# Layer norm statistics of a graph layer: per-group bn_aggr replaced by arithmetic over pairs of groups

## The chip, the cores and the metric

One core of one Trainium2 chip runs the kernel. The metric is the device time of one execution in microseconds (us), lower is better.

## The reference

```python
def _layernorm(x, axis=-1, eps=1e-05):
    m = jnp.mean(x, axis=axis, keepdims=True)
    v = jnp.var(x, axis=axis, keepdims=True)
    return (x - m) / jnp.sqrt(v + eps)
...
messages = jnp.einsum('ei,oi->eo', x[col], W) + b
out = jax.ops.segment_sum(messages * agg_weight, row, num_segments=x.shape[0])
...
x = _layernorm(x + _L0_gnn_ref(x, edge_index, W, b, agg_weight), axis=-1)
```

There are 100,000 nodes with 128 float32 features and 50,000 edges (src, dst), W is 128x128. For each edge the row x[dst] goes through W and b and is added at node src. Then every node row is normalised over its 128 features.

## The kernel before

The first 250 us sort the edges into lists (one-hot matmuls on PE, made by DVE and ACT, and scattered DMAs from POOL). The change does not touch them. The main stage follows. It walks over 196 groups of 512 nodes (group g is nodes 512g to 512g+511, as 128 partitions by 4 rows, j = 0 to 3). Four groups make a period, and a period has nine edge lists of up to 128 edges. A list is one indirect DMA on POOL (line 507, `xg<-in_x,now`), so a period has 9 gathers and the stage 441.

Every engine runs its own fixed program of rounds. `rounds` (line 326) takes a list of (step, lag): in round i, each step is issued in the order of the list for group g = i - lag. Nothing is scheduled at run time, and the engines meet through semaphores only. The steps:

- PE, round i: `aggregate(i)` (lines 663 and 669: the gathered rows times the selection tiles `sel` into a PSUM bank, and the edge counts), then `project(i-2)` (line 681, aggT times wT, and line 684, the bias by `deg`). `project(g)` waits for the copy of the sums of g (s_aggc) and for the counts of its pair g//2 (s_degc).
- ACT, round i: `keep_sums(i)` (line 1022 copies the sums to `aggT`, and for odd i line 1025 casts the counts of the pair to `deg`), `spread_of(i-3)` (line 1029, square root) and `normalise(i-4)` (line 1035, four activations 128x128 that write `y`).
- DVE, round i: `add_x(i-13)` (line 940, h = PSUM times agg_weight plus x), `select(i-7)` (line 933, one to three `sel` tiles for a group six ahead), `moments(i-13)` (line 946, four bn_stats), `invert(i-14)` (line 956, reciprocal of the root), `combine(i-13)` (line 952, four bn_aggr into `mv`), `recentre(i-14)` (line 960, shift = -mean times rstd). For g % 4 = 0, 1, 2, 3 the DVE makes 3, 1, 3, 2 selection tiles beside that group's `add_x`.
- SP: loads x eight groups ahead, and stores group g after its `normalise`.
- POOL: only the gathers, up to four periods ahead.

DVE's order and ACT's order are written out as

```python
rounds([(fetch, 0), (add_x, 13), (select, 7), (moments, 13), (invert, 14), (combine, 13),
             (recentre, 14)])
...
rounds([(keep_sums, 0), (spread_of, 3), (normalise, 4)])
```

A bn_stats result has six numbers for a row of 128: count, mean, and count times variance of its even elements, and the same three of its odd elements. bn_aggr turns them into mean and variance.

Of the kernel before, what the change touches and what calls it, by code (L numbers as in the profile page):

```python
# [16 lines left out]
def gnn_resnorm_kernel(nc, x, src, dst, W, b, agg_weight, hi_scratch, place_scratch, out, most=128):  # L17
    f32, i32 = mybir.dt.float32, mybir.dt.int32
    bf16, f16 = mybir.dt.bfloat16, mybir.dt.float16
    ALU, ACT, AX = mybir.AluOpType, mybir.ActivationFunctionType, mybir.AxisListType.X  # L20
    P = 128
    N, D = x.shape
# [39 lines left out]
    R = 8  # L62
# [6 lines left out]
    with ctx:  # L69
        def sb(name, shape, dt=f32):  # L70
            return ctx.enter_context(nc.sbuf_tensor(name, shape, dt))

        def sem(name):
            return ctx.enter_context(nc.semaphore(name))

        def at_least(eng, s, count):

            if not isinstance(count, int) or count > 0:
                eng.wait_ge(s, count)
# [13 lines left out]
        eps = sb("eps", [P, 1])  # L93
# [86 lines left out]
        h = sb("h", [P, R, 4, D])  # L180
        y = sb("y", [P, R, 4, D])
# [4 lines left out]
        aggT = sb("aggT", [P, RO, GN])  # L186
        deg = sb("deg", [P, 2, GN], bf16)
        stats = sb("stats", [P, R, 4, 6])
        mv = sb("mv", [P, R, 4, 2])
        std = sb("std", [P, R, 4])  # L190
        rstd = sb("rstd", [P, R, 4])
        shift = sb("shift", [P, R, 4])

        baw = sb("baw", [P, D])
        xg1 = sb("xg1", [P, D])
# [79 lines left out]
        s_out = sem("s_out")  # L275
        s_h = sem("s_h")
        s_stats = sem("s_stats")
        s_mv = sem("s_mv")
        s_std = sem("s_std")
        s_rstd = sem("s_rstd")  # L280
        s_y = sem("s_y")
# [44 lines left out]
        def rounds(stages):  # L326

            for i in range(GA + max(lag for _, lag in stages)):
                for stage, lag in stages:
                    g = i - lag  # L330
                    if 0 <= g < GA:
                        stage(g, g % R, g // R, g // SPAN_G, g // SPAN_G % RX, g // SPAN_G // RX)
# [358 lines left out]
        def _(dve):  # L691
# [8 lines left out]
            V = nc.vector  # L700
# [214 lines left out]
            with dve.Else():  # L915
                for period in range(RX):
                    V.tensor_copy(now[:, period].rearrange("p k w -> p (k w)"),
                                  table[:, period * LISTS:period * LISTS + LISTS].rearrange("p k w -> p (k w)")).then_inc(s_idx, 1)
                decode(head, NB)

                def fetch(g, u, n, period, m, mn):

                    if u % SPAN_G == 0 and not (g < RX * SPAN_G):
                        at_least(dve, s_agg, g - (RX - 1) * SPAN_G)
                        V.tensor_copy(now[:, m].rearrange("p k w -> p (k w)"),
                                      table[:, bass.ds(period * LISTS, LISTS)].rearrange("p k w -> p (k w)")
                                      ).then_inc(s_idx, 1)

                def select(g, u, n, period, m, mn):
                    dve.wait_ge(s_idx, period + 1)  # L930
                    at_least(dve, s_agg, g - (SPAN_G + 2))
                    for k in CLASS[u % SPAN_G]:
                        V.tensor_scalar(sel[:, m % 2, k, 0:WIDTH[k]], iota_win[:, WIN[k]:WIN[k] + WIDTH[k]],  # L933
                                        now[:, m, k, 1:2], None, ALU.is_equal).then_inc(s_sel, 1)

                def add_x(g, u, n, period, m, mn):
                    dve.wait_ge(s_out, g + 1)
                    dve.wait_ge(s_x[u], 16 * n + 16)
                    at_least(dve, s_y, 4 * g - 4 * R + 4)
                    V.scalar_tensor_tensor(h[:, u].rearrange("p j d -> p (j d)"), OUT[u % RO][:], aw[:],  # L940
                                           xt[:, u].rearrange("p j d -> p (j d)"), ALU.mult, ALU.add).then_inc(s_h, 1)

                def moments(g, u, n, period, m, mn):
                    dve.wait_ge(s_h, g + 1)
                    for j in range(4):
                        V.bn_stats(stats[:, u, j], h[:, u, j]).then_inc(s_stats, 1)  # L946

                def combine(g, u, n, period, m, mn):
                    dve.wait_ge(s_stats, 4 * g + 4)
                    dve.nop(nofuse=True)  # L950
                    for j in range(4):
                        V.bn_aggr(mv[:, u, j], stats[:, u, j]).then_inc(s_mv, 1)  # L952

                def invert(g, u, n, period, m, mn):
                    dve.wait_ge(s_std, g + 1)
                    V.reciprocal(rstd[:, u], std[:, u]).then_inc(s_rstd, 1)  # L956

                def recentre(g, u, n, period, m, mn):
                    dve.wait_ge(s_rstd, 2 * g + 1)
                    V.scalar_tensor_tensor(shift[:, u], mv[:, u, :, 0], -1.0, rstd[:, u], ALU.mult, ALU.mult  # L960
                                           ).then_inc(s_rstd, 1)

                rounds([(fetch, 0), (add_x, 13), (select, 7), (moments, 13), (invert, 14), (combine, 13),
                             (recentre, 14)])

        @block.scalar
        def _(act):
# [50 lines left out]
            with act.Else():  # L1018
                def keep_sums(g, u, n, period, m, mn):
                    act.wait_ge(s_sum, g + 1)  # L1020
                    at_least(act, s_out, g - 3)
                    nc.scalar.copy(aggT[:, u % RO], AGG[u % 2][:]).then_inc(s_aggc, 1)  # L1022
                    if u % 2:
                        act.wait_ge(s_agg, g + 1)
                        nc.scalar.copy(deg[:, g // 2 % 2], DEG[g // 2 % 2][:]).then_inc(s_degc, 1)

                def spread_of(g, u, n, period, m, mn):
                    act.wait_ge(s_mv, 4 * g + 4)
                    nc.scalar.activation(std[:, u], mv[:, u, :, 1], ACT.Sqrt, bias=eps[:]).then_inc(s_std, 1)  # L1029

                def normalise(g, u, n, period, m, mn):
                    act.wait_ge(s_rstd, 2 * g + 2)
                    at_least(act, s_st[u], 16 * n)
                    for j in range(4):
                        nc.scalar.activation(y[:, u, j], h[:, u, j], ACT.Identity, bias=shift[:, u, j:j + 1],  # L1035
                                             scale=rstd[:, u, j:j + 1]).then_inc(s_y, 1)

                rounds([(keep_sums, 0), (spread_of, 3), (normalise, 4)])


_INS = ['x', 'src', 'dst', 'L0_gnn_W', 'L0_gnn_b', 'L0_gnn_agg_weight']
# [21 lines left out]
```

## Time and profile before

| | us |
|---|---|
| median of 3 runs | 839.42 (839.25 to 842.34) |
| profiled execution | 839.92 |
| its span, first to last instruction | 838.2 |
| PE busy | 777.6 (93%) |
| DVE busy | 764.3 (91%) |
| ACT busy | 640.4 (76%) |
| POOL busy | 584.0 (70%) |
| mean granted clock of TensorE | 0.979 of full speed |

The span and the profiled execution belong to one run, and the time is 1.7 us above the span. Busy shares are means over two stages that have different limits. What one step is worth has to be read in the main stage, from the order of the instructions and from who waits for whom.

### The profile page before, as it was taken

The numbers are of one execution on the slowest core, as the hardware profiler recorded it, in microseconds if no ns is written. First come the engines' busy times: TensorE is split into PE (matmuls) and PEld (weight loads), VectorE is DVE, ScalarE is ACT, GpSimd is POOL, SyncE is SP. The second block draws the span as 40 slices with busy tenths as digits, with TensorE's granted clock in tenths as the row PEclk, the third lists the DMA queues.
The fourth block names the chain that finished last, engine by engine and source line by source line (L and its number), as shares of the span: only waits on it lengthen the run. The fifth ranks groups of instructions, "written<-read, shape, count | busy, mean of one in ns | idle before, by whom it ended". The sixth has DMA issues, their size and how long they took to land.

```text
span 838.2 us, 22501 instructions
## 1 busy us (share of the span) xinstructions
PE 777.6 (93%) x7063; PEld 649.2 (77%) x7063; DVE 764.3 (91%) x3474; ACT 640.4 (76%) x1658; POOL 584.0 (70%) x610
## 2 busy tenths in 40 slices
PE   2979999999974999999999999999999999999994
PEld 2855666666643888888898889888898988888994
DVE  6979999999975999999999999999998999999996
ACT  0045676676661888889898898898888998888897
POOL 3046777777765777777777777777777777777770
PEclk9979999999996999999999999999999999999998
DMA  3012122122104577777777777777777777777773
GB/s 87 19 51 71 60 78 78 54 77 78 53 16 143 178 219 239 239 232 239 229 240 241 239 241 226 238 238 236 233 238 231 235 245 234 233 239 235 229 240 113
DMA packets 80818, 147.63 MB, mean 176 GB/s; under 512 B 19152, under 2 KB 20188, under 8 KB 80700
## 3 DMA queue, kind: packets, MB, share of 16 engines
q1 hardware_dynamic: 62076, 117.10, 42.3%
q0 software_dynamic: 18624, 29.08, 13.8%
q8 instruction: 58, 0.95, 0.5%
q14 instruction: 60, 0.49, 0.2%
HBM read 94.19 MB, written 51.93 MB: 174 GB/s over the span
## 4 chain that ended last, share of the span: by engine, by line
POOL 51%; issue 17%; DVE 1%; PE 1%; DMA 1%; ACT 0%; POOLq 0%; ACTq 0%
POOL xg L507 50%; POOL place_scratch L470 1%; DMA xg<-in_x,now 1%; PE bank L663 0%; ACT y L1035 0%; DVE stats L946 0%; DVE h L940 0%; PE bank L681 0%; DVE mv L952 0%; POOLq L69 0%; POOLq L505 0%; PE bank L669 0%; PE bank L684 0%; ACTq L69 0%; DVE rstd L956 0%
## 5 line engine op out<-in xcount | busy, mean ns | idle before, releaser
L507 POOL DMA_INDIRECT xg<-in_x,now x441 | 426.7, 968 | 142.4 <-issue 142.4
L1035 ACT ACTIVATE y<-h,shift,rstd 128x128 f32<-128x128 f32 x784 | 320.1, 479 | 0.0
L663 PE MATMUL bank<-sel,xg 128*128 128x308 f32 (+11 forms) x1370 | 290.0, 352 | 25.7 <-DVE sel L933 14.4
L663 PEld LDWEIGHTS bank<-sel,xg 128*128 128x128 f32 x1370 | 226.7, 192 | 65.6 <-issue 16.9
L681 PE MATMUL bank<-wT,aggT 128*128 128x128 f32 x1568 | 217.8, 282 | 0.0
L681 PEld LDWEIGHTS bank<-wT,aggT 128*128 128x128 f32 x1568 | 190.1, 191 | 6.6
L470 POOL DMA_INDIRECT place_scratch<-word_col,place_row x141 | 144.4, 1024 | 55.1 <-issue 52.1
L940 DVE SCALAR_TENSOR_TENSOR h<-bank,aw,xt 128x512 f32<-128x512 f32 x196 | 146.7, 748 | 32.9 <-PE bank L684 30.2
L946 DVE BATCH_NORM_STATS2 stats<-h 128x6 f32<-128x128 f32 x784 | 169.0, 277 | 0.2
L933 DVE TENSOR_SCALAR sel<-iota_win,now 128x308 f32<-128x308 f32 (+1 forms) x441 | 150.3, 388 | 0.0
L1022 ACT COPY aggT<-bank 128x512 f32<-128x512 f32 x196 | 110.9, 566 | 28.6 <-PE bank L663 27.3
L618 PE MATMUL bank<-oh_t,oh_s 128*128 128x441 bf16 x500 | 106.9, 352 | 0.8 <-ACT oh_s L1001 0.7
L1029 ACT ACTIVATE std<-mv,eps 128x4 f32<-128x4 f32 x196 | 58.3, 298 | 55.7 <-DVE mv L952 52.6
L669 PE MATMUL bank<-sel,ones_deg 128*128 128x308 bf16 (+11 forms) x685 | 92.9, 251 | 0.0
L832 DVE TENSOR_SCALAR oh_s<-iota_nb,slot,word_col 128x128 bf16<-128x128 f16 x250 | 86.3, 345 | 0.0
L834 DVE TENSOR_SCALAR oh_t<-iota_nb,t_now 128x441 bf16<-128x441 f16 x250 | 85.8, 343 | 0.0
L1001 ACT ACTIVATE oh_s<-oh_s,ratio_col 128x128 bf16<-128x128 bf16 x250 | 81.5, 397 | 3.3 <-DVE oh_s L832 2.9
L952 DVE BATCH_NORM_AGGREGATE mv<-stats 128x2 f32<-128x6 f32 x784 | 75.1, 158 | 6.8 <-issue 1.5
L684 PE MATMUL bank<-b,deg 128*128 128x128 bf16 x784 | 75.8, 219 | 0.0
L618 PEld LDWEIGHTS bank<-oh_t,oh_s 128*128 128x128 bf16 x500 | 44.2, 98 | 34.9 <-DVE oh_t L834 4.1
L669 PEld LDWEIGHTS bank<-sel,ones_deg 128*128 128x128 bf16 x685 | 61.5, 106 | 8.3 <-issue 0.3
L684 PEld LDWEIGHTS bank<-b,deg 128*128 128x128 bf16 x784 | 60.7, 98 | 2.3
(145 smaller groups left out, 676.3 us busy)
## 6 DMA issues: line engine op xcount, KB each, us to landing
xt<-in_x SPq DMA_DIRECT2D x195, 256.0 KB
out<-y SPq DMA_DIRECT2D x195, 256.0 KB
hi_row<-hi_scratch SPq DMA_DIRECT2D x25, 512.0 KB
xg<-in_x,now POOLq DMA_INDIRECT x441, 3.7
place_scratch<-word_col,place_row POOLq DMA_INDIRECT x141
place_scratch<-scattered SPq DMA_DIRECT2D x1, 441.0 KB, 6.5
scattered<-place_scratch SPq DMA_DIRECT2D x1, 441.0 KB, 3.1
src_rows<-in_src SPq DMA_DIRECT2D x1, 192.0 KB
```

What stands on the lines that cost most here:

```text
L470: nc.gpsimd.indirect_dma_start(out=place_scratch, out_offset=bass.IndirectOffsetOnAxis(ap=place_row[:, k, i:i + 1], axis=0), in_=word_col[ ...
L507: nc.gpsimd.indirect_dma_start(out=xg[:, m, k], out_offset=None, in_=x, in_offset=bass.IndirectOffsetOnAxis(ap=now[:, m, k, 0:1], axis=0)) ...
L618: last = nc.tensor.matmul(TABLES[w][:, 0:NB], hot, oh_t[:, no % RING], start=(no == 0), stop=False, skip_group_check=True)
L663: last = nc.tensor.matmul(sums[:, nodes], xg[:, ring, k], sel[:, half, k, cols], start=(i == 0), stop=(i == len(lists) - 1), skip_group_ch ...
L669: last = nc.tensor.matmul(counts_of[:, nodes], ones_deg[:, q], selh[:, half, k, cols], start=(q == 0 and i == 0), stop=(q == 1 and i == le ...
L681: nc.tensor.matmul(OUT[u % RO][:, nodes[j]], aggT[:, u % RO, nodes[j]], wT[:], start=(j == 0), stop=False, skip_group_check=True)
L684: last = nc.tensor.matmul(OUT[u % RO][:, nodes[j]], deg[:, g // 2 % 2, nodes[j]], b3[:, q], start=False, stop=True, skip_group_check=True)
L933: V.tensor_scalar(sel[:, m % 2, k, 0:WIDTH[k]], iota_win[:, WIN[k]:WIN[k] + WIDTH[k]], now[:, m, k, 1:2], None, ALU.is_equal).then_inc(s_s ...
L940: V.scalar_tensor_tensor(h[:, u].rearrange("p j d -> p (j d)"), OUT[u % RO][:], aw[:], xt[:, u].rearrange("p j d -> p (j d)"), ALU.mult, A ...
L946: V.bn_stats(stats[:, u, j], h[:, u, j]).then_inc(s_stats, 1)
L1022: nc.scalar.copy(aggT[:, u % RO], AGG[u % 2][:]).then_inc(s_aggc, 1)
L1035: nc.scalar.activation(y[:, u, j], h[:, u, j], ACT.Identity, bias=shift[:, u, j:j + 1], scale=rstd[:, u, j:j + 1]).then_inc(s_y, 1)
```

## The change

The statistics of two groups (a pair, p = g//2, eight rows per partition) are combined at once, at the odd group of the pair. The four bn_aggr per group go. In their place stand, once per pair and on 128x8 operands: `split` (the difference of the two half means, the sum of the two half M2, the sum of the two half means), `square` (a quarter of the squared difference), `variance` (M2 sum / 128 plus that). The root, the reciprocal and the shift are also done once per pair. The lags change: `invert` and `recentre` from 14 to 15, `normalise` from 4 to 5.

```diff
--- before.py
+++ after.py
@@ -186,10 +186,14 @@
         aggT = sb("aggT", [P, RO, GN])
         deg = sb("deg", [P, 2, GN], bf16)
         stats = sb("stats", [P, R, 4, 6])
-        mv = sb("mv", [P, R, 4, 2])
-        std = sb("std", [P, R, 4])
-        rstd = sb("rstd", [P, R, 4])
-        shift = sb("shift", [P, R, 4])
+        apart = sb("apart", [P, 2, 8])
+        within = sb("within", [P, 2, 8])
+        both = sb("both", [P, 4, 8])
+        between = sb("between", [P, 2, 8])
+        var = sb("var", [P, 2, 8])
+        std = sb("std", [P, 4, 8])
+        rstd = sb("rstd", [P, 4, 8])
+        shift = sb("shift", [P, 4, 8])
 
         baw = sb("baw", [P, D])
         xg1 = sb("xg1", [P, D])
@@ -275,7 +279,9 @@
         s_out = sem("s_out")
         s_h = sem("s_h")
         s_stats = sem("s_stats")
-        s_mv = sem("s_mv")
+        s_parted = sem("s_parted")
+        s_between = sem("s_between")
+        s_var = sem("s_var")
         s_std = sem("s_std")
         s_rstd = sem("s_rstd")
         s_y = sem("s_y")
@@ -945,23 +951,47 @@
                     for j in range(4):
                         V.bn_stats(stats[:, u, j], h[:, u, j]).then_inc(s_stats, 1)
 
-                def combine(g, u, n, period, m, mn):
-                    dve.wait_ge(s_stats, 4 * g + 4)
-                    dve.nop(nofuse=True)
-                    for j in range(4):
-                        V.bn_aggr(mv[:, u, j], stats[:, u, j]).then_inc(s_mv, 1)
+                def split(g, u, n, period, m, mn):
+                    if u % 2:
+                        dve.wait_ge(s_stats, 4 * g + 4)
+                        at_least(dve, s_y, 4 * g - 28)
+                        six = stats[:, u - 1:u + 1].rearrange("p r j s -> p (r j) s")
+                        V.tensor_tensor(apart[:, g // 2 % 2], six[:, :, 1], six[:, :, 4], ALU.subtract).then_inc(s_parted, 1)
+                        V.tensor_tensor(within[:, g // 2 % 2], six[:, :, 2], six[:, :, 5], ALU.add).then_inc(s_parted, 1)
+                        V.tensor_tensor(both[:, g // 2 % 4], six[:, :, 1], six[:, :, 4], ALU.add).then_inc(s_parted, 1)
+
+                def square(g, u, n, period, m, mn):
+                    if u % 2:
+                        p = g // 2
+                        dve.wait_ge(s_parted, 3 * p + 1)
+                        V.scalar_tensor_tensor(between[:, p % 2], apart[:, p % 2], 0.25, apart[:, p % 2], ALU.mult, ALU.mult
+                                               ).then_inc(s_between, 1)
+
+                def variance(g, u, n, period, m, mn):
+                    if u % 2:
+                        p = g // 2
+                        dve.wait_ge(s_between, p + 1)
+                        dve.wait_ge(s_parted, 3 * p + 2)
+                        at_least(dve, s_std, p - 1)
+                        V.scalar_tensor_tensor(var[:, p % 2], within[:, p % 2], 1.0 / D, between[:, p % 2], ALU.mult, ALU.add
+                                               ).then_inc(s_var, 1)
 
                 def invert(g, u, n, period, m, mn):
-                    dve.wait_ge(s_std, g + 1)
-                    V.reciprocal(rstd[:, u], std[:, u]).then_inc(s_rstd, 1)
+                    if u % 2:
+                        p = g // 2
+                        dve.wait_ge(s_std, p + 1)
+                        at_least(dve, s_y, 8 * (p - 3))
+                        V.reciprocal(rstd[:, p % 4], std[:, p % 4]).then_inc(s_rstd, 1)
 
                 def recentre(g, u, n, period, m, mn):
-                    dve.wait_ge(s_rstd, 2 * g + 1)
-                    V.scalar_tensor_tensor(shift[:, u], mv[:, u, :, 0], -1.0, rstd[:, u], ALU.mult, ALU.mult
-                                           ).then_inc(s_rstd, 1)
-
-                rounds([(fetch, 0), (add_x, 13), (select, 7), (moments, 13), (invert, 14), (combine, 13),
-                             (recentre, 14)])
+                    if u % 2:
+                        p = g // 2
+                        dve.wait_ge(s_rstd, 2 * p + 1)
+                        V.scalar_tensor_tensor(shift[:, p % 4], both[:, p % 4], -0.5, rstd[:, p % 4], ALU.mult, ALU.mult
+                                               ).then_inc(s_rstd, 1)
+
+                rounds([(fetch, 0), (add_x, 13), (select, 7), (moments, 13), (split, 13), (invert, 15), (square, 13),
+                        (recentre, 15), (variance, 13)])
 
         @block.scalar
         def _(act):
@@ -1025,17 +1055,21 @@
                         nc.scalar.copy(deg[:, g // 2 % 2], DEG[g // 2 % 2][:]).then_inc(s_degc, 1)
 
                 def spread_of(g, u, n, period, m, mn):
-                    act.wait_ge(s_mv, 4 * g + 4)
-                    nc.scalar.activation(std[:, u], mv[:, u, :, 1], ACT.Sqrt, bias=eps[:]).then_inc(s_std, 1)
+                    if u % 2:
+                        p = g // 2
+                        act.wait_ge(s_var, p + 1)
+                        at_least(act, s_rstd, 2 * (p - 3) - 1)
+                        nc.scalar.activation(std[:, p % 4], var[:, p % 2], ACT.Sqrt, bias=eps[:]).then_inc(s_std, 1)
 
                 def normalise(g, u, n, period, m, mn):
-                    act.wait_ge(s_rstd, 2 * g + 2)
+                    p, half = g // 2, u % 2 * 4
+                    act.wait_ge(s_rstd, 2 * p + 2)
                     at_least(act, s_st[u], 16 * n)
                     for j in range(4):
-                        nc.scalar.activation(y[:, u, j], h[:, u, j], ACT.Identity, bias=shift[:, u, j:j + 1],
-                                             scale=rstd[:, u, j:j + 1]).then_inc(s_y, 1)
-
-                rounds([(keep_sums, 0), (spread_of, 3), (normalise, 4)])
+                        nc.scalar.activation(y[:, u, j], h[:, u, j], ACT.Identity, bias=shift[:, p % 4, half + j:half + j + 1],
+                                             scale=rstd[:, p % 4, half + j:half + j + 1]).then_inc(s_y, 1)
+
+                rounds([(keep_sums, 0), (spread_of, 3), (normalise, 5)])
 
 
 _INS = ['x', 'src', 'dst', 'L0_gnn_W', 'L0_gnn_b', 'L0_gnn_agg_weight']
```

The order of instructions on DVE, before, for one group with g % 4 = 1, from its `add_x` (h) to its neighbour's shift. Here sel, stats, mv, rstd and shift are the tiles of the steps above:

```order
L940 SCALAR_TENSOR_TENSOR h<-bank,aw,xt 128x512 [waits s_y,s_x1,s_out]
L933 TENSOR_SCALAR sel<-iota_win,now 128x307 [waits s_agg,s_idx]
L946 BN_STATS stats<-h 128x6 [waits s_h]
L946 BN_STATS stats<-h 128x6 x3
L956 RECIPROCAL rstd<-std 128x4 [waits s_std]
L952 BN_AGGR mv<-stats 128x2 [waits s_stats]
L952 BN_AGGR mv<-stats 128x2 x3
L960 SCALAR_TENSOR_TENSOR shift<-mv,rstd 128x4 [waits s_rstd]
```

After the change, a group with g % 4 = 1 and the start of the next. The reciprocal and the shift in these rows belong to the pair before:

```order
L946 SCALAR_TENSOR_TENSOR h<-bank,aw,xt 128x512 [waits s_y,s_x5,s_out]
L939 TENSOR_SCALAR sel<-iota_win,now 128x307 [waits s_agg,s_idx]
L952 BN_STATS stats<-h 128x6 [waits s_h]
L952 BN_STATS stats<-h 128x6 x3
L959 TENSOR_TENSOR apart<-stats 128x8 [waits s_y,s_stats]
L960 TENSOR_TENSOR within<-stats 128x8
L961 TENSOR_TENSOR both<-stats 128x8
L984 RECIPROCAL rstd<-std 128x8 [waits s_y,s_std]
L967 SCALAR_TENSOR_TENSOR between<-apart 128x8 [waits s_parted]
L990 SCALAR_TENSOR_TENSOR shift<-both,rstd 128x8 [waits s_rstd]
L976 SCALAR_TENSOR_TENSOR var<-within,between 128x8 [waits s_std,s_parted,s_between]
L946 SCALAR_TENSOR_TENSOR h<-bank,aw,xt 128x512 [waits s_y,s_x6,s_out]
```

What moved: the four bn_aggr are gone, seven 128x8 instructions stand behind bn_stats of an odd group, and none behind bn_stats of an even group. The shift of a pair (groups g-3 and g-2) comes behind `add_x` and bn_stats of odd group g.

The order on ACT, before, two rounds (odd, then even). aggT and deg are the copies from PSUM, std the root, y the normalised rows:

```order
L1022 COPY aggT<-bank 128x512 [waits s_out,s_sum]
L1025 CAST deg<-bank 128x512 [waits s_agg]
L1029 ACTIVATE std<-mv,eps 128x4 [waits s_mv]
L1035 ACTIVATE y<-h,shift,rstd 128x128 [waits s_st7,s_rstd]
L1035 ACTIVATE y<-h,shift,rstd 128x128 x3
L1022 COPY aggT<-bank 128x512 [waits s_out,s_sum]
L1029 ACTIVATE std<-mv,eps 128x4 [waits s_mv]
L1035 ACTIVATE y<-h,shift,rstd 128x128 [waits s_st0,s_rstd]
L1035 ACTIVATE y<-h,shift,rstd 128x128 x3
```

After the change, an odd round, an even round and the start of the next odd one:

```order
L1052 COPY aggT<-bank 128x512 [waits s_out,s_sum]
L1055 CAST deg<-bank 128x512 [waits s_agg]
L1069 ACTIVATE y<-h,shift,rstd 128x128 [waits s_st0,s_rstd]
L1069 ACTIVATE y<-h,shift,rstd 128x128 x3
L1052 COPY aggT<-bank 128x512 [waits s_out,s_sum]
L1062 ACTIVATE std<-var,eps 128x8 [waits s_rstd,s_var]
L1069 ACTIVATE y<-h,shift,rstd 128x128 [waits s_st1,s_rstd]
L1069 ACTIVATE y<-h,shift,rstd 128x128 x3
L1052 COPY aggT<-bank 128x512 [waits s_out,s_sum]
L1055 CAST deg<-bank 128x512 [waits s_agg]
L1069 ACTIVATE y<-h,shift,rstd 128x128 [waits s_st2,s_rstd]
```

What moved: the root is now in even rounds only. The four activations of an odd round belong to the even group of a pair and wait on s_rstd for that pair's shift. Behind them stand the next two copies and the next cast of the counts.

## Rows read from the trace of the kernel before

**Rows 1.** The page, part 4: the chain that ended last, its shares by engine.

```profile
POOL 51%; issue 17%; DVE 1%; PE 1%; DMA 1%; ACT 0%; POOLq 0%; ACTq 0%
```

**Rows 2.** Line 507, POOL's gathers: duration ns min/median/max, starts; then who waited.

```profile
L507 POOL DMA_INDIRECT xg<-in_x,now x441: 947/952/1132, 256.8 to 816.6; - x147
...
  PEld bank L663: 14.3, 22
  PE bank L663: 10.2, 20
```

**Rows 3.** Waits, 330 to 800 us: engine line, releaser, total us, times, longest.

```profile
ACT std L1029 <- DVE mv L952: 43.4, 112, 0.8
DVE h L940 <- PE bank L684: 18.7, 51, 1.3
...
DVE mv L952 <- issue: 1.3, 5, 0.4
```

**Rows 4.** Timeline, DVE, 616 to 622 us: start, length, instruction, idle time.

```profile
616.24 0.75 DVE L940 SCALAR_TENSOR_TENSOR h<-bank,aw,xt 128x512 f32<-128x512 f32 x1
...
619.28 0.74 DVE L940 SCALAR_TENSOR_TENSOR h<-bank,aw,xt 128x512 f32<-128x512 f32 x1
...
620.23 0.86 DVE L946 BATCH_NORM_STATS2 stats<-h 128x6 f32<-128x128 f32 x4
...
621.20 0.38 DVE L952 BATCH_NORM_AGGREGATE mv<-stats 128x2 f32<-128x6 f32 x4
```

**Rows 5.** One small instruction on DVE, by line: ns min/median/max, first and last start.

```profile
L952 DVE BATCH_NORM_AGGREGATE mv<-stats x784: 146/149/184, 274.1 to 832.3; 128x2 f32<-128x6 f32 x196
...
L956 DVE RECIPROCAL rstd<-std x196: 151/158/177, 276.4 to 832.8; 128x4 f32<-128x4 f32 x196
...
L960 DVE SCALAR_TENSOR_TENSOR shift<-mv,rstd x196: 127/130/168, 276.9 to 833.0; 128x4 f32<-128x4 f32 x196
```

**Rows 6.** Timeline, ACT, 618 to 622 us.

```profile
618.02 0.56 ACT L1022 COPY aggT<-bank 128x512 f32<-128x512 f32 x1
618.48 0.58 ACT L1025 CAST deg<-bank 128x512 bf16<-128x512 f32 x1
619.33 0.30 ACT L1029 ACTIVATE std<-mv,eps 128x4 f32<-128x4 f32 x1 [0.27 <-DVE mv L952]
619.53 1.64 ACT L1035 ACTIVATE y<-h,shift,rstd 128x128 f32<-128x128 f32 x4
621.07 0.57 ACT L1022 COPY aggT<-bank 128x512 f32<-128x512 f32 x1
621.61 0.30 ACT L1029 ACTIVATE std<-mv,eps 128x4 f32<-128x4 f32 x1
```

**Rows 7.** Timeline, PE and its weight loads, 614 to 618 us.

```profile
614.84 1.14 PE L681 MATMUL bank<-wT,aggT 128*128 128x128 f32 x8
...
617.82 1.13 PE L681 MATMUL bank<-wT,aggT 128*128 128x128 f32 x8
...
614.81 0.97 PEld L681 LDWEIGHTS bank<-wT,aggT 128*128 128x128 f32 x8
```

**Rows 8.** Timeline, add_x of groups 3, 191, 195, then the end of the stage.

```profile
280.15 0.75 DVE L940 SCALAR_TENSOR_TENSOR h<-bank,aw,xt 128x512 f32<-128x512 f32 x1
...
819.39 0.75 DVE L940 SCALAR_TENSOR_TENSOR h<-bank,aw,xt 128x512 f32<-128x512 f32 x1 [0.44 <-PE bank L684]
...
829.94 0.74 DVE L940 SCALAR_TENSOR_TENSOR h<-bank,aw,xt 128x512 f32<-128x512 f32 x1
...
830.72 0.88 DVE L946 BATCH_NORM_STATS2 stats<-h 128x6 f32<-128x128 f32 x4
...
832.65 3.17 ACT L1035 ACTIVATE y<-h,shift,rstd 128x128 f32<-128x128 f32 x8
```

**Rows 9.** The page, part 5, POOL's gathers: busy us, mean ns of one, idle before.

```profile
L507 POOL DMA_INDIRECT xg<-in_x,now x441 | 426.7, 968 | 142.4 <-issue 142.4
```

## The prediction

> **What bounds the kernel now.** I read the chain of waits first. Half of the span is POOL's gathers and a sixth is their issue [rows 1]. One gather takes 0.95 us, and they start one behind the other from 256.8 to 816.6 us [rows 2]. That is 559.8 / 440 = 1.272 us each, 11.45 us for the nine of a period. POOL waits for nobody there, and PE's first matmuls of a group wait for rows that have only just landed, 22 times [rows 2]. So in the main stage POOL sets the pace. PE, DVE and ACT follow close behind: ACT's root waits 43.4 us for bn_aggr and DVE's add_x 18.7 us for PE, between 330 and 800 us [rows 3]. Such waits cost nothing as long as the gathers are slower. From add_x of group 3 to that of group 191 are 539.24 us, 47 periods of 11.47 [rows 8]. A change on DVE or ACT can matter in two ways only: through a ring of waits among the three engines that becomes longer than 11.47 us a period, or through the end, after the last gather.
>
> **What is saved.** Per pair, eight bn_aggr, two reciprocals and two shifts go (0.38 us for four bn_aggr [rows 4], 0.158 and 0.130 us [rows 5]). Seven instructions on 128x8 come. I price them by the nearest rows: the reciprocal 0.16, each of the others 0.13 as the shift [rows 5]. When they follow each other without a wait, one starts (0.38 - 0.149) / 3 = 0.077 us behind the other, as bn_aggr does [rows 4, 5]. ACT loses one root per pair, 0.20 us from its start to the next instruction [rows 6]. All of this is time of engines that wait anyway. The gathers cover it, so it is worth nothing in the main stage. Not a single gather is removed, so a gain cannot come from there.
>
> **What is added: a wait in ACT's order.** Let T be the start of add_x of an odd group g. The shift of the pair before (groups g-3, g-2) is now issued on DVE behind add_x and bn_stats of g, because `invert` and `recentre` have lag 15 and act on odd groups. In its round g+2, ACT does the copy of g+2, the cast of the counts, and then normalise(g-3), which needs exactly this shift. Behind it in ACT's queue stand the copy and root of the next round, normalise(g-2), the copy of g+4 and the cast for the pair (g+3, g+4). PE's project(g+3) waits for that cast, and add_x(g+4) comes one PE round later. That is a ring from T of g to T of g+4, one period. Its length, for g % 4 = 1:
>
> - bn_stats ends at 621.09, 1.81 us behind add_x at 619.28 [rows 4]: 1.81.
> - First instruction of `split` behind it: 0.11, as bn_aggr now starts at 621.20 [rows 4].
> - Three of `split` at 0.077: 0.23. Reciprocal 0.16 [rows 5]. 0.04 from the end of an instruction to the start of one that waits for it on its semaphore (bn_aggr ends at 621.58, the root starts at 621.61 [rows 4, 6], rounded up). Shift 0.13 [rows 5], and 0.04 to ACT. Together 0.60. `square` runs beside the reciprocal.
> - So normalise(g-3) starts at T + 2.52. From normalise to the copy 1.54 (619.53 to 621.07), copy 0.46 (618.02 to 618.48, the copy to the cast), root 0.20, normalise(g-2) 1.54, copy 0.46, cast 0.58 [rows 6]: 4.78. The cast ends at T + 7.30.
> - 0.04 to PE. From the first weight load of project to add_x: 614.81 to 616.24, 1.43 [rows 4, 7]. So add_x(g+3) starts at T + 8.77.
> - One PE round, project to project without a gap: 614.84 to 617.82, 2.98 [rows 7]. add_x(g+4) cannot start before T + 11.75.
>
> 11.75 is over 11.47 by 0.28 us. If that holds, the ring takes over as the bound, and the gathers run ahead. 47 periods cost 47 x 0.28 = **13.0 us**. Before the change there was no such ring: normalise(g) needed a shift issued in the same DVE round as the bn_aggr that the root just before it waited for, and the root waited 0.8 us at most [rows 3].
>
> **The end.** From add_x of group 195 to the end of bn_stats are now 830.72 + 0.88 - 829.94 = 1.66 us, and y is ready at 835.82, 5.88 behind add_x [rows 8]. After the change normalise(192) also waits for the shift behind these bn_stats: 1.66 + 0.11 + 0.60 = 2.37. Then come normalise(192) 1.54, root 0.20, normalise(193) and (194) 1.54 each, (195) 1.63: 8.82. That is **2.9 us** more. The bn_aggr and reciprocals saved in the last rounds shorten nothing that is not already in this sum. The last period itself I take as it is.
>
> **Fetch gaps.** The engines show a few gaps without any releaser, up to 0.4 us (DVE 1.3 us in five of them [rows 3]). They are hidden by the gathers today and would lie on the ring: I add **1 us**, between 0 and 4.
>
> Sum: 13.0 + 2.9 + 1 = 16.9 us on the profiled execution's 839.92, 856.8. The median of the runs lies 0.5 below that execution, so I predict **856.3 us**.
>
> **Where the unknown lies.** No row shows a 128x8 float32 tensor_tensor. If the three start 0.05 us apart and the first follows its wait in 0.04, the ring is 0.15 shorter, 11.60, and the time 849. If each of the small ones starts only when the former has ended, three of `split` take 0.39 instead of 0.23, and reciprocal, `square` and shift 0.29 instead of 0.20 up to the shift's start: 0.25 longer, 12.00, 868. I take the middle, since bn_aggr, on operands as small, shows the spacing of 0.077.
>
> What the two-input instructions do to POOL's gathers is one more unknown. Now and then a shift, which reads two SBUF tiles, takes 168 ns and not 130 [rows 5], and a gather 1132 and not 952 [rows 2]; the trace does not say which blocks which. If each of the four on the ring that read two tiles (three of `split`, shift) is held by 0.04 each time, the ring grows by 0.16 and the time by 7.5, to 864. The Trainium skill, "SBUF — State Buffer", section "Who interferes with whom", has a rule that would make it so: a Vector instruction with two SBUF inputs and a GpSimd instruction that reads SBUF exclude each other, and the one that starts second waits. By that rule the change is against itself, with twelve such instructions a period for four shifts before. The trace agrees only in part: the median of the shift is 3 ns above its minimum, so most are not held.
>
> **The rivals.**
> 1. The ring governs, as above: 856.3, by itself 847 to 864. For it: all of its terms but 0.60 are read from rows, and it closes over engines that issue in order. 0.72.
> 2. Not slower: the ring fits under the gathers. That needs 0.28 us less than I sum, nearly half of the 0.71 us between bn_stats and ACT's start, or a wait that I place one round too late on PE. It is decided at 11.47 us a period. Then only the end is paid: 839.4 + 2.9 = 842.3, within 0.5%. 0.12.
> 3. The small ones do not overlap: 868. Against it stands bn_aggr's spacing. 0.07.
> 4. The two-input instructions are held: 864. 0.06.
> 5. Faster: the gathers take 968 ns in the mean [rows 9] and 952 in the median [rows 2]. If DVE's saved instructions were what stretches them, and the ring did not exist, 441 x 0.016 = 7 us would come back, less 2.9 at the end: 835. For it speaks only that something stretches some gathers. 0.03.
>
> That the change does less than it says I exclude: in the order of instructions bn_aggr is gone and the lags are as written.
>
> **The numbers.** A measurement of this kernel can tell about 0.5% from no change. Rivals 1, 3 and 4 are slower by more (0.85), rival 2 is within (0.12), rival 5 faster (0.03). The range runs from rival 2 to a little beyond rival 4, 842 to 866. It leaves out rivals 3 and 5 (0.10) and the thin ends of the others.
>
> **What would show it.** In the changed kernel's profile ACT's normalise waits for DVE's shift about once per pair, some 1 to 3 us each, and the wait for bn_aggr is gone. PE's project waits for ACT's cast of the counts. The waits for gathered rows shrink. The period is 11.75 us, so add_x of group 191 comes 552 us behind that of group 3 and not 539. y of group 195 ends 8.8 us behind its add_x. If PE still waits for gathered rows to the end and the period is 11.47, rival 2 was right. If `split` shows starts 0.13 apart, rival 3. If POOL's gathers or DVE's small instructions have a mean well over their minimum, rival 4.

## The result: 2.5% slower

The changed kernel takes 862.5 us (median of ten runs, 859.57 to 866.1), the kernel before 841.74 us in ten runs beside it (839.25 to 843.54). The ratio is 1.0251, 95% interval 1.0229 to 1.0272. Forecast were 856.3 us, a range of 842 to 866, and "slower" with 0.85. All ratios here compare executions at a granted clock of about 0.98: one of e5_four_behind below, 984.98 us at 0.756, is left out of its ratio.

The profiled execution of the change took 864.39 us. Its page, head and part 1 (busy us, share of the span, instructions), then part 4, the chain that ended last:

```profile
span 862.3 us, 22097 instructions
...
PE 780.7 (91%) x7063; PEld 648.8 (75%) x7063; DVE 748.9 (87%) x2984; ACT 610.8 (71%) x1560; POOL 585.9 (68%) x610
...
PE 34%; ACT 14%; issue 11%; POOL 7%; DVE 6%; DMA 1%; ACTq 0%; POOLq 0%
```

DVE is busy 15 us less than before and ACT 30 us less, and the span is 24.1 us longer. POOL's share of the chain has fallen from 51% [rows 1] to 7%, and PE, ACT and DVE, 2% together before, now make 54%: the end is now set by engines that wait for each other. The gathers, by their line (ns min/median/max, first and last start), with who waited for them:

```profile
L513 POOL DMA_INDIRECT xg<-in_x,now x441: 947/952/1127, 257.8 to 818.9; - x147
...
  PEld bank L669: 3.2, 5
  PE bank L669: 2.0, 3
```

They are as long as before in the median, and the last starts 2.3 us later, at 818.9. POOL may run up to four periods ahead, so the slower ring hardly holds it. But PE waits for them 5 times and not 22 [rows 2]. The waits between 330 and 800 us (engine line, releaser, total us, times, longest):

```profile
ACT y L1069 <- DVE shift L990: 86.7, 76, 1.7
DVE h L946 <- PE bank L690: 50.5, 92, 0.8
PEld bank L687 <- ACT aggT L1052: 30.3, 39, 0.9
PE bank L687 <- ACT aggT L1052: 24.2, 39, 0.7
```

These are the three sides of the ring, a circle of waits that leads from one period's add_x to the next one's: normalise waits for DVE's shift nearly once a pair, project waits for ACT once a period (39 times in 470 us, which is 39 periods), add_x waits for PE. The root's 43.4 us of waiting for bn_aggr [rows 3] has no counterpart here. The ring itself, from add_x of a group with g % 4 = 1, in the timeline of DVE:

```profile
609.12 0.75 DVE L946 SCALAR_TENSOR_TENSOR h<-bank,aw,xt 128x512 f32<-128x512 f32 x1 [0.58 <-PE bank L690]
609.79 0.42 DVE L939 TENSOR_SCALAR sel<-iota_win,now 128x307 f32<-128x307 f32 x1
610.13 0.86 DVE L952 BATCH_NORM_STATS2 stats<-h 128x6 f32<-128x128 f32 x4
611.03 0.17 DVE L959 TENSOR_TENSOR apart<-stats 128x8 f32<-128x8 f32 x1
611.12 0.20 DVE L960 TENSOR_TENSOR within<-stats 128x8 f32<-128x8 f32 x1
611.24 0.16 DVE L961 TENSOR_TENSOR both<-stats 128x8 f32<-128x8 f32 x1
611.33 0.19 DVE L984 RECIPROCAL rstd<-std 128x8 f32<-128x8 f32 x1
611.44 0.11 DVE L967 SCALAR_TENSOR_TENSOR between<-apart 128x8 f32<-128x8 f32 x1
611.55 0.17 DVE L990 SCALAR_TENSOR_TENSOR shift<-both,rstd 128x8 f32<-128x8 f32 x1
...
618.05 0.75 DVE L946 SCALAR_TENSOR_TENSOR h<-bank,aw,xt 128x512 f32<-128x512 f32 x1 [0.68 <-PE bank L690]
...
621.02 0.75 DVE L946 SCALAR_TENSOR_TENSOR h<-bank,aw,xt 128x512 f32<-128x512 f32 x1 [0.49 <-PE bank L690]
```

of ACT:

```profile
611.75 1.65 ACT L1069 ACTIVATE y<-h,shift,rstd 128x128 f32<-128x128 f32 x4 [1.47 <-DVE shift L990]
613.31 0.56 ACT L1052 COPY aggT<-bank 128x512 f32<-128x512 f32 x1
613.77 0.30 ACT L1062 ACTIVATE std<-var,eps 128x8 f32<-128x8 f32 x1
613.98 1.64 ACT L1069 ACTIVATE y<-h,shift,rstd 128x128 f32<-128x128 f32 x4
615.51 0.56 ACT L1052 COPY aggT<-bank 128x512 f32<-128x512 f32 x1
615.98 0.58 ACT L1055 CAST deg<-bank 128x512 bf16<-128x512 f32 x1
```

and of PE:

```profile
616.66 1.13 PE L687 MATMUL bank<-wT,aggT 128*128 128x128 f32 x8 [0.62 <-ACT aggT L1052]
...
619.63 1.13 PE L687 MATMUL bank<-wT,aggT 128*128 128x128 f32 x8
```

Read them as one chain (start times): add_x 609.12, shift ends 611.72, normalise starts 611.75, the cast ends 616.56, project starts 616.66, add_x of the even group 618.05, add_x of the next period's odd group 621.02. That is 11.90 us, with no gather in it. The profile puts PE's wait down to the copy of the sums (L1052). That copy ends at 616.07, the cast (L1055) at 616.56, and PE starts 0.1 us behind the cast.

Groups 3, 191 and 195 (DVE), then the end (DVE's shift and ACT):

```profile
280.85 0.75 DVE L946 SCALAR_TENSOR_TENSOR h<-bank,aw,xt 128x512 f32<-128x512 f32 x1
...
840.89 0.75 DVE L946 SCALAR_TENSOR_TENSOR h<-bank,aw,xt 128x512 f32<-128x512 f32 x1 [0.97 <-PE bank L690]
...
851.14 0.73 DVE L946 SCALAR_TENSOR_TENSOR h<-bank,aw,xt 128x512 f32<-128x512 f32 x1
...
853.30 0.17 DVE L990 SCALAR_TENSOR_TENSOR shift<-both,rstd 128x8 f32<-128x8 f32 x1
```

```profile
853.51 1.65 ACT L1069 ACTIVATE y<-h,shift,rstd 128x128 f32<-128x128 f32 x4 [0.62 <-DVE shift L990]
855.06 0.28 ACT L1062 ACTIVATE std<-var,eps 128x8 f32<-128x8 f32 x1
855.25 4.71 ACT L1069 ACTIVATE y<-h,shift,rstd 128x128 f32<-128x128 f32 x12
```

The 24.1 us between the two spans (838.2 and 862.3), by these rows and [rows 8]:

| piece | before | after | difference |
|---|---|---|---|
| start to add_x of group 3 | 280.15 | 280.85 | +0.7 |
| group 3 to 191, 47 periods | 539.24 (11.47 each) | 560.04 (11.92 each) | +20.8 |
| group 191 to 195 | 10.55 | 10.25 | -0.3 |
| add_x of 195 to the last y | 5.88 | 8.82 | +2.9 |
| the last store | 2.38 | 2.34 | 0 |

### The profile page after: what moved, and what is told of

The parts are those of the page before. It is cut to its first block, busy times and chain, and to the rows that moved or that the text cites. A ratio compares the mean times of both kernels' runs of the same rounds, so it can differ in the third digit from the quotient of the medians.

```text
span 862.3 us, 22097 instructions
## 1 busy us (share of the span) xinstructions
PE 780.7 (91%) x7063; PEld 648.8 (75%) x7063; DVE 748.9 (87%) x2984; ACT 610.8 (71%) x1560; POOL 585.9 (68%) x610
## 4 chain that ended last, share of the span: by engine, by line
PE 34%; ACT 14%; issue 11%; POOL 7%; DVE 6%; DMA 1%; ACTq 0%; POOLq 0%
PE bank L669 14%; PE bank L687 14%; ACT y L1069 10%; POOL xg L513 6%; ACT aggT L1052 3%; PE bank L675 3%; PE bank L690 3%; DVE stats L952 3%; POOL place_scratch L476 1%; ACT std L1062 1%; DVE within L960 1%; DVE shift L990 1%; DMA xg<-in_x,now 1%; DVE sel L939 1%; DVE rstd L984 0%
## 5 line engine op out<-in xcount | busy, mean ns | idle before, releaser
L1052 ACT COPY aggT<-bank 128x512 f32<-128x512 f32 x196 | 110.8, 565 | 23.9 <-PE bank L669 23.9
L1055 ACT CAST deg<-bank 128x512 bf16<-128x512 f32 x98 | 56.9, 581 | 0.0
L1008 ACT CAST before_now<-bank 56x272 bf16<-56x272 f32 x25 | 9.5, 379 | 66.1 <-PE bank L569 66.1
```

## The experiments

The theory: the time goes into the ring (shift of a pair issued behind the next pair's bn_stats, normalise of the even group waiting for it, the cast of the counts behind that, PE waiting for the cast) and into the end, behind add_x of group 195. The rivals: the new arithmetic costs it, as DVE work, or through its two-input reads beside the gathers, or the gathers themselves are slowed. Each table below gives the ratio to the kernel before with its 95% interval and, from the timeline, the period (group 3 to 191, over 47).

### The ring opened in three ways, and the ring without the arithmetic

e1_norm_lag6:

```diff
-                rounds([(keep_sums, 0), (spread_of, 3), (normalise, 5)])
+                rounds([(keep_sums, 0), (spread_of, 3), (normalise, 6)])
```

> The changed kernel with normalise one round later (lag 6 instead of 5). Ring theory: normalise of the even group then stands behind a root that is ready no earlier than the shift it needs, so the wait for the shift (109.5 us in the changed kernel) goes, the period returns to 11.45 to 11.5 us, and only the longer end (about 3 us) is paid: 842 to 847 us, ratio to the kernel before 1.003 to 1.006. Rival, the arithmetic itself (seven small DVE instructions a pair, two-input reads beside the gathers) costs the time: stays at about 1.02 to 1.025, 860 us or more.

e2_inv_lag14:

```diff
-                rounds([..., (split, 13), (invert, 15), (square, 13), (recentre, 15), (variance, 13)])
+                rounds([..., (split, 13), (invert, 14), (square, 13), (recentre, 14), (variance, 13)])
```

> The changed kernel with invert and recentre back at lag 14, so the shift of a pair is issued one DVE round earlier; normalise stays at lag 5, the arithmetic is untouched. Ring theory: the ring loses one DVE round (about 2.8 us of 11.9), the gathers bound again, 841 to 845 us, ratio 1.000 to 1.005. Rival, the arithmetic costs the time: ratio 1.02 or more.

e9_shift_first:

```diff
-                rounds([(fetch, 0), (add_x, 13), (select, 7), (moments, 13), (split, 13), (invert, 15), (square, 13),
-                        (recentre, 15), (variance, 13)])
+                rounds([(fetch, 0), (invert, 15), (add_x, 13), (select, 7), (recentre, 15), (moments, 13), (split, 13),
+                        (square, 13), (variance, 13)])
```

> The changed kernel with DVE's reciprocal ahead of add_x and the shift behind select, both still in the same round (lag 15), normalise at lag 5. Ring theory: the shift comes about 1.3 to 1.6 us earlier in its round, the ring shrinks to 10.3 to 10.6 us, under the gathers' 11.45: 841 to 845 us, ratio 1.000 to 1.005. If it is the lags alone that count and not the place in the round: ratio 1.02 or more.

e3_pair_bn_aggr keeps the pairs and the lags and takes the arithmetic back:

```diff
-                def split(g, u, n, period, m, mn):
...
+                def combine(g, u, n, period, m, mn):
+                    dve.wait_ge(s_stats, 4 * g + 4)
+                    dve.nop(nofuse=True)
+                    for j in range(4):
+                        V.bn_aggr(mv[:, u, j], stats[:, u, j]).then_inc(s_mv, 1)
...
-                rounds([..., (moments, 13), (split, 13), (invert, 15), (square, 13), (recentre, 15), (variance, 13)])
+                rounds([..., (moments, 13), (invert, 15), (combine, 13), (recentre, 15)])
```

The root and the shift read `mv` of both groups of the pair there.

> Pairs, one root, reciprocal and shift for eight tiles and the lags 15 and 5 as in the change, but mean and variance from four bn_aggr per group as before. Ring theory: the ring is there, a little shorter, since the shift comes 0.42 us behind bn_stats and not 0.56: period 11.75 to 11.8, so 13 to 16 us in the main stage and 3 at the end, ratio 1.018 to 1.023, 856 to 861 us. Rival, the arithmetic costs the time: ratio 1.000 to 1.005.

| kernel | median us | ratio | period | add_x of 195 to last y |
|---|---|---|---|---|
| e1_norm_lag6 | 844.91 | 1.0009 (0.9993 to 1.0026) | 11.49 | 8.91 |
| e2_inv_lag14 | 846.26 | 1.0034 (1.0017 to 1.0051) | 11.53 | 7.26 |
| e9_shift_first | 841.23 | 0.9975 (0.9956 to 0.9994) | 11.49 | 7.26 |
| e3_pair_bn_aggr | 863.56 | 1.0239 (1.0205 to 1.0272) | 11.89 | 8.65 |

The kernel before took 844.19 us in this comparison. All seven new instructions are in the first three kernels, and the main stage is back at the gathers' pace. In the fourth the five that replace bn_aggr are gone, with only the reciprocal and the shift left on eight columns, and it is slow. So the arithmetic does not cost the time, and the place of the shift does. The waits of e1, 330 to 800 us:

```profile
ACT std L1062 <- DVE var L976: 59.8, 76, 1.2
```

The wait for the shift is gone, and the root's wait, which costs nothing, has taken its place. e1's 1.0009 is below its 1.003 to 1.006. Its end is 3.0 us longer as told, but groups 191 to 195 take 9.58 us and not 10.55. Most of that is not a saving on DVE: in the kernel before PE waits there for the rows of the last gather, and in e1 it does not. The kernel before:

```profile
819.92 1.56 PE L663 MATMUL bank<-sel,xg 128*128 128x114 f32 x8 [0.57 <-DMA xg<-in_x,now]
```

From add_x of group 192 to that of 195, behind this wait, the kernel before takes 6.89 us and e1 6.69. So the work saved is worth 0.2 us there, which I had put at nothing. The two kernels with six gathers below, neither of which waits for rows, differ by the same 0.2 from group 191 to 195 (9.77 and 9.57).

e3's period is above the 11.75 to 11.8 that I gave, and its ratio a little above the 1.018 to 1.023. One wait of its list stands out against the other kernels':

```profile
DVE mv L952 <- DVE stats L946: 9.1, 20, 0.5
```

Elsewhere a bn_aggr starts 0.11 us behind bn_stats [rows 4], so these 20 stops of 0.46 us, once in two periods, come from something else. All stand in front of the bn_aggr of a group with g % 8 = 0, and hold up the add_x behind it, at which the ring begins. What they are was not tried. They are not the whole of e3's loss: the periods between them still take 11.63 to 11.78 us, over 11.47, and ACT waits for the shift or the reciprocal 79 times in this stretch.

e9 shows that not the lag as such decides. The shift is in the same DVE round, only ahead of bn_stats:

```profile
601.95 0.19 DVE L984 RECIPROCAL rstd<-std 128x8 f32<-128x8 f32 x1
602.19 0.75 DVE L946 SCALAR_TENSOR_TENSOR h<-bank,aw,xt 128x512 f32<-128x512 f32 x1
...
603.44 0.16 DVE L990 SCALAR_TENSOR_TENSOR shift<-both,rstd 128x8 f32<-128x8 f32 x1
603.51 0.87 DVE L952 BATCH_NORM_STATS2 stats<-h 128x6 f32<-128x128 f32 x4
```

It is ready 1.41 us behind add_x and not 2.60, so 1.2 us earlier, a little less than the 1.3 to 1.6 that I gave. ACT still waits for it (74.1 us in all between 330 and 800 us), but the ring, an estimated 11.9 - 1.2 = 10.7 us, is now shorter than the gathers' period, and the wait is free.

Since e9 came out slightly below 1 and its trace did not say why, the same kernel ran again, twelve times, as e11_shift_first_again.

> The kernel with the reciprocal ahead of add_x and the shift behind select once more, in more rounds. Its trace accounts for +1 us (end 1.4 longer, last period 0.3 shorter, main stage as before) while its first ratio was 0.9975. If the gain is real, below 0.999 again; if it was the spread between executions, 0.999 to 1.003.

It took 841.37 us, ratio 0.9993 (0.9981 to 1.0004). So it is as fast as the kernel before, and the first ratio was within the spread between executions. None of the versions beats the kernel before by what can be measured.

### The same four instructions on the ring and off it

The change itself beside them (e0_change_again):

> The changed kernel as it is, for the comparison with the next two on one chip: ratio 1.023 to 1.027, period 11.9 us.

e4_four_ahead and e5_four_behind add four 128x8 instructions per pair and differ in the place only:

```diff
+                def extra(g, u, n, period, m, mn):
+                    if u % 2:
+                        six = stats[:, u - 1:u + 1].rearrange("p r j s -> p (r j) s")
+                        for i in range(4):
+                            V.tensor_tensor(spare[:, i], six[:, :, 1], six[:, :, 4], ALU.add)
...
# e4_four_ahead
+                rounds([..., (split, 13), (extra, 13), (invert, 15), (square, 13), (recentre, 15), (variance, 13)])
# e5_four_behind
+                rounds([..., (split, 13), (invert, 15), (square, 13), (recentre, 15), (variance, 13), (extra, 13)])
```

> The changed kernel with four more 128x8 tensor_tensor per pair (the sum of the half means again, into a spare tile) ahead of the reciprocal. Ring theory: each is 0.085 us on the ring, so the period grows by 0.34 us, 47 periods cost 16 us more: ratio 1.042 to 1.046, about 878 us. Rival, DVE work as such or its reads beside the gathers cost the time: the same growth wherever the four stand, so the same as the next kernel.

> The same four extra instructions per pair, but behind the variance, at the end of the same DVE round. Ring theory: the shift is issued before them, so they are not on the ring, and DVE has idle time behind them: 0 to 2 us, ratio 1.023 to 1.028. Rival, DVE work as such: as the kernel with the four ahead, ratio 1.042 to 1.046.

| kernel | median us | ratio | period |
|---|---|---|---|
| e0_change_again | 862.26 | 1.0255 (1.0227 to 1.0283) | 11.86 |
| e4_four_ahead | 875.58 | 1.0412 (1.0384 to 1.0439) | 12.18 |
| e5_four_behind | 862.9 | 1.0244 (1.0204 to 1.0285) | 11.85 |

Four instructions lengthen the period by 0.32 us ahead of the shift (0.33 us in the timeline of DVE, below, from their start to the reciprocal's) and by nothing behind it. DVE work and reads beside the gathers are the same in both. This is the cleanest evidence for the ring. e4's ratio is a little under the 1.042 to 1.046 that I gave. e4's DVE:

```profile
601.02 0.41 DVE L998 TENSOR_TENSOR spare<-stats 128x8 f32<-128x8 f32 x4
601.35 0.19 DVE L985 RECIPROCAL rstd<-std 128x8 f32<-128x8 f32 x1
```

### Does the ring close through the cast?

e10_act_ahead_of_cast:

```diff
                     if u % 2:
+                        nc.scalar.copy(spare[:], ones[:])
                         act.wait_ge(s_agg, g + 1)
                         nc.scalar.copy(deg[:, g // 2 % 2], DEG[g // 2 % 2][:]).then_inc(s_degc, 1)
```

> The changed kernel with one more ACT copy 128x128 (SBUF to SBUF, into a spare tile) between the copy of the sums and the cast of the counts, once per pair. Question: does the ring close through the cast (s_degc) or through the copy of the sums (s_aggc), to which the trace puts PE's wait down. Through the cast: the extra copy delays it by about 0.38 us once a period, 47 periods cost 18 us more, period 12.25, ratio 1.045 to 1.05. Through the copy: the extra one stands behind it, and ahead of the next wait for the shift, so nothing changes: ratio 1.023 to 1.028.

It took 870.42 us, ratio 1.0339 (1.0322 to 1.0357), period 12.02. Its ACT, then its PE:

```profile
607.34 0.30 ACT L1055 COPY spare<-ones 128x128 f32<-128x128 f32 x1
607.54 0.58 ACT L1057 CAST deg<-bank 128x512 bf16<-128x512 f32 x1
...
608.22 1.13 PE L688 MATMUL bank<-wT,aggT 128*128 128x128 f32 x8 [0.55 <-issue]
```

The extra copy holds ACT for 0.20 us and not 0.38, so my price was wrong by half. PE again starts 0.1 us behind the cast's end, now at 608.12. The period grew by 0.10 to 0.16 (against the 11.92 and 11.86 of the change's two traces), where the copy of the sums as the link would have given nothing. The ring closes through the cast of the counts, not through the copy to which the profile puts the wait down.

Why 0.10 to 0.16 and not 0.20? One stretch of the ring, from add_x of a group with g % 4 = 1 to the end of its bn_stats, differs from trace to trace. Taken out of the period, it leaves nearly the same rest (9.98 to 10.02 us) in every kernel with the change's ring, 0.2 us more with the copy, and 0.33 more with e4's four instructions (means over 47 periods, us; e8 follows below):

| trace | period | add_x to the end of bn_stats | rest |
|---|---|---|---|
| the change | 11.92 | 1.90 | 10.02 |
| e0_change_again | 11.86 | 1.85 | 10.01 |
| e5_four_behind | 11.85 | 1.84 | 10.01 |
| e8_change_six | 11.81 | 1.83 | 9.98 |
| e10_act_ahead_of_cast | 12.02 | 1.82 | 10.20 |
| e4_four_ahead | 12.18 | 1.84 | 10.34 |

### Six gathers a period instead of nine

POOL skips lists 2, 5 and 7 and PE does not wait for them. PE multiplies zeros in their place, so the messages of these edges are missing from the output.

```diff
-                    for k in CLASS[u % SPAN_G]:
+                    for k in [k for k in CLASS[u % SPAN_G] if k not in (2, 5, 7)]:
```

> The kernel before with three of the nine gathers of a period left out (lists 2, 5 and 7; the messages of their edges are missing from the output, PE multiplies zeros in their place). The gathers then need 7.6 us a period and PE becomes the bound, whose four rounds take 11.13 us: 16 us less in the main stage, ratio 0.975 to 0.985, 820 to 829 us. If the gathers do not set the pace: ratio 1.00.

> The changed kernel with normalise at lag 6 and the same three gathers a period left out. What the change saves on DVE and ACT would show here if it were covered by the gathers alone. My theory: PE's 11.13 us a period stand behind the gathers, so nothing shows: the same as the kernel before with six gathers plus the 3 us of the end, ratio 0.978 to 0.990. Rival, the saving is worth something once the gathers are out of the way: 3 us or more below the kernel before with six gathers.

> The changed kernel with the same three gathers a period left out. Ring theory: the ring holds no gather, so the time hardly moves: ratio 1.018 to 1.027, period 11.9. Rival, the change slows the gathers or waits for them: the time falls by 10 us or more as in the kernel before.

| kernel | median us | ratio | period |
|---|---|---|---|
| e6_before_six | 821.68 | 0.9772 (0.9745 to 0.9799) | 11.13 |
| e7_norm6_six | 826.95 | 0.9827 (0.9804 to 0.9849) | 11.14 |
| e8_change_six | 858.55 | 1.0197 (1.0173 to 1.0221) | 11.81 |

The kernel before was bound by the gathers: without a third of them it falls to the 11.13 us of PE's four rounds. The changed kernel keeps its ring. In e8 POOL waits 175.6 us for the lists, which DVE hands out at the ring's pace:

```profile
POOL xg L513 <- DVE now L931: 175.6, 39, 4.8
ACT y L1069 <- DVE shift L990: 88.3, 80, 1.6
```

And with the ring open (e7) the work saved on DVE and ACT shows nothing even with the gathers out of the way, since PE stands next: same period as e6, and an end 3.0 us longer (8.92 against 5.87 from add_x of 195). The rest of e7's 5 us lies at the start in these two traces (add_x of group 3 at 279.5 and 277.8).

## Why the prediction was right, and where it was off

1. **What bounds the kernel: right.** The gathers set the pace before (e6), and POOL's gathers are not what became slower.
2. **What is saved is worth nothing: nearly right.** It is worth nothing in the main stage (e1, e7), and 0.2 us in the last period, which I had put at 0. The change's last period is 0.3 us shorter for several reasons at once: PE no longer waits for rows in it, but for casts.
3. **The ring: the mechanism is right, its length was mis-sized.** I gave 11.75 us and 13.0 us for 47 periods; the trace has 11.92 on average and 20.8, which is 7.8 more. My whole sum gave 16.9 us and the profiled spans differ by 24.1. The 7.8 us are the whole of that miss: the other pieces (start +0.7, last period -0.3, the 1 us kept for fetch gaps) nearly cancel. Term by term, for the ring at 609.12:

| term | told | measured |
|---|---|---|
| add_x to the end of bn_stats | 1.81 | 1.87 |
| to the first of `split` | 0.11 | 0.04 |
| three of `split` | 0.23 | 0.30 |
| reciprocal to shift | 0.20 | 0.22 |
| shift, and on to normalise | 0.17 | 0.20 |
| normalise to the end of the cast | 4.78 | 4.81 |
| cast to add_x(g+3) | 1.47 | 1.49 |
| one PE round | 2.98 | 2.97 |
| sum | 11.75 | 11.90 |

The three of `split` start 0.09 to 0.12 apart instead of 0.077, and each 128x8 instruction is some 0.04 longer than I priced it, while the first of `split` comes 0.07 sooner: 0.05 in all. The larger part is the first term, 1.81 told. Over the 47 rings of the changed kernel it is 1.90 on average, between 1.82 and 2.03. The same stretch in the kernel before has a mean of 1.84, so the row that I took was at the short end, but even the mean would have given a third of the difference only. When a ring bounds, every such stretch is paid in full, 47 times.

What lengthens it is the `sel` instruction in it, and the trace says when. In the changed kernel it takes 0.37, 0.42 and 0.58 us in turn, and the periods are 11.81, 11.90 and 12.01 us in the same turn. DVE's `sel` beside a gather of POOL, a long one and a usual one:

```profile
585.46 0.95 POOL L513 DMA_INDIRECT xg<-in_x,now  x1 [0.30 <-issue]
585.97 0.58 DVE L939 TENSOR_SCALAR sel<-iota_win,now 128x307 f32<-128x307 f32 x1
...
490.78 0.37 DVE L939 TENSOR_SCALAR sel<-iota_win,now 128x307 f32<-128x307 f32 x1
490.87 1.10 POOL L513 DMA_INDIRECT xg<-in_x,now  x1 [0.30 <-issue]
```

Between 330 and 800 us, each of the 55 `sel` that start 0.51 to 0.70 us behind the start of a gather ends 1.08 to 1.09 us behind that start, so it takes up to 0.58 (and those that start 0.06 to 0.08 us ahead of a gather take 0.42). And the other way round: the 68 gathers (of 369) that start 0.09 to 0.22 us behind the start of a `sel` take 1.00 to 1.10 us and end 1.19 to 1.20 behind that start; the median of the other gathers is 0.952. So the two hold each other, which the prediction had left open. In e10, with all nine gathers, the ring's `sel` falls outside of these stretches in all periods but one, and the mean of the term is 1.82, as it is 1.83 in e8 with six: it is not the number of gathers that counts but where in a gather the ring meets it.

4. **Fetch gaps, 1 us: smaller.** The list of waits between 330 and 800 us has two gaps of 0.3 us on DVE without a releaser, none on ACT or PE, and of the two only this one, ahead of add_x, can be on the ring:

```profile
DVE h L946 <- issue: 0.3, 1, 0.3
```

5. **The end: right,** 8.82 us told and measured.
6. **Rival 2** (ring under the gathers) would have needed 0.28 us less, and the ring was 0.17 longer instead. **Rival 3** (no overlap of the small ones) is out: they start 0.09 to 0.12 apart at lengths of 0.16 to 0.20. **Rival 5** (faster) is out by the time. **Rival 4** (two-input instructions held) is out at its price, but not altogether: e5 has four more of them per pair at no cost, and the median of `apart` is 1 ns above its minimum:

```profile
L959 DVE TENSOR_TENSOR apart<-stats x98: 172/173/232, 277.6 to 852.8; 128x8 f32<-128x8 f32 x98
```

But 13 of the 79 `apart` between 330 and 800 us take 224 to 232 ns, and they are those that start less than 0.06 us ahead of a gather's start. On the ring it is `within` that is met so, in every third one: in the ring above it takes 0.20 us, at 611.12, where a gather starts too. That is some 0.04 us in one ring of three, where the rival had 0.16 in each.

So the rule from the Trainium skill's page "SBUF — State Buffer", weighed in the prediction for these instructions, is borne out only where one meets the start of a gather, for 0.03 to 0.06 us. The section "Who interferes with whom" of that page of the Trainium skill also names `tensor_scalar` as one that can, under conditions on its operands, take both ports and then exclude the gathers' engine. The trace of the ring's `sel` agrees with an exclusion in both directions, by the figures above. Whether the ports are its cause was not tried.

## What to carry to other kernels

In a pipeline with orders written out by hand, a lag is a promise about two engines at once. Before batching over pairs, follow one item from the instruction that now comes later through everything queued behind its reader, until the ring closes, and compare its length with the pace of the bound. A ring 0.45 us too long, 4% of a period, cost 2.5% of the time here, with no engine busy for more than 91% of it. If it is too long, look for the reader that waits: one more round of lag for it (e1), or its operand ahead of the long instructions in its round (e9), brings the whole loss in the main stage back. And save work only where it is on the path: 15 us less of DVE and 30 us less of ACT were worth some 0.2 us here.

## What the runs showed of the hardware

- Seven small float32 instructions on 128x8 start 0.09 to 0.12 us apart on DVE while each takes 0.11 to 0.20 us (the ring shown); four tensor_tensor in a row cost 0.33 us (e4).
- A 128x128 copy on ACT from SBUF to SBUF holds the engine for 0.20 us (e10), while one of normalise's activations on the same shape (with scale and bias tiles) takes 0.39 us to the next: 1.56 us from the first to the copy behind the four.
- DVE's `sel` (tensor_scalar, 128x307 float32, 0.37 us) and POOL's gathers (0.95 us) hold each other: `sel` takes up to 0.58 us when it starts 0.51 to 0.70 us into a gather, and a gather up to 1.10 us when it starts 0.09 to 0.22 us into a `sel`. bn_stats, and the two-input 128x8 instructions away from a gather's start, show nothing of it.
- Stops of 0.46 us recur in front of a bn_aggr whose input is done (e3), in one order of instructions and not in another. Their cause is open.
